# Rotation squares and sine products on VectorE instead of Pool, a bound matmul of 128 rows, and a new static order

### What is the reference?

```python
Q = apply_rope(split_heads(x @ Wq.T)); K = apply_rope(split_heads(x @ Wk.T)); V = split_heads(x @ Wv.T)
#   apply_rope(t) = t * cos + swap_pairs(t) * sin;  16 heads of 64, 2048 positions, width 1024
probs = softmax(where(causal, Q @ K.T / 8, -inf))
x = layernorm(x + (probs @ V) @ Wo.T)
bw = mean(|w|, axis=1) * sign(w)                      # for w1 and w2
h = gelu(x @ bw1.T + b1);  x = layernorm(x + h @ bw2.T + b2)
```

### What does the change do?

The square and the sine product keep their operands and waits and go from Pool's program to VectorE's. The bound matmul multiplies 128 rows instead of 64; rows 64 to 127 of its right operand are zeros. The planner gets other durations, looks 5 steps further ahead for Q and K (`QD`), keeps 1200 ns between the end of a reduction and its B unit and 500 ns between the squares and their N unit (`SLACK`), counts no mode switch for B, and models a port that Pool operations and some VectorE operations take in turns (`LOCKS`, `port`). So the order of all engines is a new one.

```diff
-MM = 222.0
+MM = 220.0
-QD = 20
+QD = 25
+SLACK = {"B": 1200, "N": 500}
 NS = {
-    "qk_evict": 610, "rope_cos": 600, "rope": 500, "n_reduce": 1400, "n_bound": 950, "v_evict": 610,
+    "qk_evict": 620, "rope_cos": 340, "rope": 345, "n_reduce": 1000, "n_bound": 640, "v_evict": 620,
...
-    "square": 1080, "rope_sin": 1200, "n_root": 1300, "att": 1260, "ln_root": 1010, "ln_out": 3500,
+    "square": 345, "rope_sin": 340, "n_root": 950, "att": 1240, "ln_root": 1010, "ln_out": 3500,
...
+LOCKS = ("rope_cos", "rope", "square", "rope_sin", "w1_abs", "w2_abs", "n_bound", "n_reduce")
...
         key, ns, size = it[4:7]
         self.events.append((t, len(self.events), key))
+        if e == "POOL" and size is None or e == "DVE" and key[0] in LOCKS:
+            if key[0] in ("n_bound", "n_reduce"):
+                ns = max(ns, self.port + 200 - t)
+            else:
+                ns += max(0, self.port - t)
+            self.port = t + ns
         self.free[e] = t + ns
...
-        return max(ended[x] for x in need)
+        return max(ended[x] for x in need) + SLACK.get(k, 0)
...
-        self.to_mode({"N": 32, "B": 65}.get(u[0], 128))
+        self.to_mode({"N": 32}.get(u[0], 128))
...
-            job("POOL", "square", (u,), [("qk_evict", u), sq], 2)
-            job("POOL", "rope_sin", (u,), [("swap", u)], 3)
+            job("DVE", "square", (u,), [("qk_evict", u), sq], 2)
+            job("DVE", "rope_sin", (u,), [("swap", u)], 2)
...
-    onesb = small("onesb", [64, 128], BF16)
+    onesb = small("onesb", [128, 128], BF16)
...
-    nrhs = [cols[0:64, 60:62].bitcast(BF16), cols[0:64, 70:72].bitcast(BF16)]
+    nrhs = [cols[:, 60:62].bitcast(BF16), cols[:, 70:72].bitcast(BF16)]
...
     def pool_prog(e):
         e.memset(onesb, 1.0).then_inc(SEM["v_one"], 1)
+        for rhs in nrhs:
+            e.memset(rhs, 0.0).then_inc(SEM["v_one"], 1)
...
     def dve_prog(e):
...
+            elif what == "square":
+                i = qk_no[ev[1]]
+                e.wait_ge(SEM["raw_ev"], i + 1)
+                if i >= 4:
+                    e.wait_ge(SEM["fill_done"], units[("N",) + qk_units[i - 4][1:]] + 1)
+                e.tensor_tensor(sqb[i % 4], raw[i % 5], raw[i % 5], ALU.mult).then_inc(
+                    SEM["square"], 1)
+            elif what == "rope_sin":
...
+                e.wait_ge(SEM["swap%d" % (i % 5)], 64 * (i // 5 + 1))
+                e.tensor_tensor(swp[i % 5], swp[i % 5], sinb[:, b * 512:(b + 1) * 512],
+                                ALU.mult).then_inc(SEM["rope_sin"], 1)
...
-                e.tensor_scalar(nrhs[i % 2], sel4, nmax, None, ALU.mult).then_inc(
+                e.tensor_scalar(nrhs[i % 2][0:64, :], sel4, nmax, None, ALU.mult).then_inc(
```

More of the change, by code:

```diff
@@ L60 @@
 NS = {
-    "qk_evict": 610, "rope_cos": 600, "rope": 500, "n_reduce": 1400, "n_bound": 950, "v_evict": 610,
-    "num": 1400, "w1_abs": 3050, "w2_abs": 1300, "w2_sum": 2330, "a_evict": 160, "z_evict": 650,
+    "qk_evict": 620, "rope_cos": 340, "rope": 345, "n_reduce": 1000, "n_bound": 640, "v_evict": 620,
+    "num": 1410, "w1_abs": 2550, "w2_abs": 1220, "w2_sum": 2330, "a_evict": 160, "z_evict": 650,
     "w_add": 1450, "ln_mean": 200, "ln_norm": 750, "t_evict": 620, "f_mul": 1230, "f_add": 1180,
     "f_stat": 1700, "f_norm": 740, "den": 2130, "w1_sign": 950, "w2_sign": 950, "gelu": 770,
-    "square": 1080, "rope_sin": 1200, "n_root": 1300, "att": 1260, "ln_root": 1010, "ln_out": 3500,
+    "square": 345, "rope_sin": 340, "n_root": 950, "att": 1240, "ln_root": 1010, "ln_out": 3500,
     "f_root": 920,
 }
+LOCKS = ("rope_cos", "rope", "square", "rope_sin", "w1_abs", "w2_abs", "n_bound", "n_reduce")
 EVICT = {"Q": "qk_evict", "K": "qk_evict", "V": "v_evict", "N": "n_reduce", "B": "n_bound", "A": "a_evict",
@@ L80, in __init__ @@
         self.made, self.fifo = 0, {}
-        self.wire = 0.0
+        self.wire = self.port = 0.0
         self.t, self.mode = 0.0, 128
@@ L818, in pool_prog @@
         e.memset(mhalf, -0.5).then_inc(SEM["v_one"], 1)
-        e.wait_ge(SEM["v_one"], 5)
+        e.wait_ge(SEM["v_one"], 7)
         n_wv = 0
@@ L841, in pool_prog @@
                 e.dma_start(out=wo, in_=wop).then_inc(SEM["wo_ld"], 16)
[L842 to L856, removed]
             elif what == "n_root":
@@ L1141, in dve_prog @@
                 e.tensor_copy(raw[i % 5], bank(u)).then_inc(SEM["raw_ev"], 1)
+            elif what == "square":
[6 more added lines that the diff above has]
+            elif what == "rope_sin":
+                i = qk_no[ev[1]]
+                b = ev[1][2]
+                if ev[1][1] == 0 and b < 2:
+                    e.wait_ge(SEM["c_sin%d" % b], 16)
+                e.wait_ge(SEM["swap%d" % (i % 5)], 64 * (i // 5 + 1))
+                e.tensor_tensor(swp[i % 5], swp[i % 5], sinb[:, b * 512:(b + 1) * 512],
+                                ALU.mult).then_inc(SEM["rope_sin"], 1)
             elif what == "rope_cos":
```

### What does the profiler show before the change?

How to read it: one execution, slowest core, us unless ns; L and a number is a source line. 1 busy time by engine, 2 the same in 40 slices (tenths; PEclk the granted TensorE clock), 3 DMA queues, 4 the chain that set the end, 5 groups by cost and what they waited for, 6 DMA issues and landing times.

```text
span 2089.2 us, 33082 instructions; the slowest of 8 cores (2070.8 to 2089.2 us)
## 1 busy us (share of the span) xinstructions
PE 1918.4 (92%) x9732; PEld 825.6 (40%) x9732; DVE 955.6 (46%) x1444; ACT 978.8 (47%) x1154; POOL 724.0 (35%) x725
## 2 busy tenths in 40 slices
PE   5889998888988899779799999999999999999998
PEld 2333333333333333233234444444444444444443
DVE  3566666866557756475342232423314133231203
ACT  1567786877867788677773022030211303122130
POOL 2444455655448667584432110211102112020000
PEclk8999999999999999899899999999999999999999
DMA  8241323246233323531332121222212122120201
GB/s 135 66 99 54 81 77 90 80 93 149 76 98 83 97 75 90 149 85 47 131 117 93 61 81 54 99 71 71 91 42 101 61 81 81 51 73 22 78 1 61
DMA packets 86555, 169.52 MB, mean 81 GB/s; under 512 B 14448, under 2 KB 55664, under 8 KB 84720
## 3 DMA queue, kind: packets, MB, share of 16 engines
q1 hardware_dynamic: 79904, 144.32, 21.0%
q0 software_dynamic: 6480, 23.07, 6.6%
HBM read 127.49 MB, written 46.14 MB: 83 GB/s over the span
## 4 chain that ended last, share of the span: by engine, by line
PE 69%; issue 8%; DMA 6%; DVE 6%; ACT 4%; SPq 3%; POOL 2%; DVEq 0%; ACTq 0%; POOLq 0%
PE psS L1037 21%; PE psP L1062 19%; PE psP L1020 6%; PE psF L934 5%; PE psF L971 5%; PE psS L996 5%; DMA AR<-AR 4%; ACT AR L1084 3%; PE psF L942 3%; SPq L727 3%; PE psF L1062 3%; PE psS L1005 1%; DVE AR L1141 1%; DVE AR L1208 1%; DMA AR<-w2p 1%
## 5 line engine op out<-in xcount | busy, mean ns | idle before, releaser
L1084 ACT ACTIVATE AR<-psS,cols 128x1024 bf16<-128x1024 f32 (+3 forms) x640 | 599.8, 982 | 253.3 <-PE psS L996 130.8
L1123 ACT ACTIVATE AR<-psS,b1s,a 128x512 bf16<-128x512 f32 x256 | 198.9, 777 | 731.5 <-PE psS L1037 731.5
L1037 PE MATMUL psS<-AR 128*128 128x512 bf16 x2048 | 458.0, 379 | 0.1
L1062 PE MATMUL psP<-AR 128*128 128x512 fp8e4 x1792 | 391.3, 379 | 0.2 <-DVE AR L1298 0.2
L934 PE MATMUL psF<-AR 128*128 128x512 bf16 x1024 | 271.9, 392 | 43.7 <-DMA AR<-wkp 16.7
L1020 PE MATMUL psP<-AR 128*128 128x512 bf16 (+3 forms) x1280 | 300.4, 359 | 0.1
L1037 PEld LDWEIGHTS psS<-AR 128*128 128x128 fp8e4 x2048 | 198.0, 98 | 228.9 <-issue 0.8
L1062 PEld LDWEIGHTS psP<-AR 128*128 128x128 bf16 x1792 | 174.5, 98 | 212.7 <-issue 5.4
L996 PE MATMUL psS<-AR 64*128 64x512 bf16 (+3 forms) x1280 | 205.6, 361 | 54.1 <-ACT AR L1084 44.4
L908 POOL TENSOR_SCALAR AR<-AR 128x1 f32<-128x1 f32 x32 | 7.0, 219 | 630.5 <-DVE AR L1316 630.5
L1298 DVE TENSOR_TENSOR AR<-psP,AR 128x1024 f32<-128x1024 f32 x28 | 34.3, 1224 | 384.9 <-PE psP L1062 384.9
(11 more groups left out here) (71 smaller groups left out, 1581.6 us busy)
## 6 DMA issues: line engine op xcount, KB each, us to landing
AR<-AR SPq DMA_DIRECT2D x512, 32.0 KB, 1.9
AR<-w1p SPq DMA_DIRECT2D x32, 512.0 KB, 4.4
AR<-w2p SPq DMA_DIRECT2D x32, 512.0 KB, 3.9
AR<-xs SPq DMA_DIRECT2D x32, 512.0 KB, 4.0
x_d<-AR SPq DMA_DIRECT2D x32, 512.0 KB, 2.6
AR<-x_d SPq DMA_DIRECT2D x32, 512.0 KB, 3.3
y<-AR SPq DMA_DIRECT2D x32, 512.0 KB, 2.6
AR<-xp POOLq DMA_DIRECT2D x8, 1024.0 KB, 11.0
```

Of the source, the lines that this page charges most:

```text
L1037: mm = e.matmul(psS[:, (fc % 4) * 512:(fc % 4 + 1) * 512], bw1[:, dc, fc * 128:(fc + 1) * 128], src[:, :, dc, :], start=(dc == 0), stop=(d ...
L1062: mm = e.matmul(ps[:, hf * 512:(hf + 1) * 512], h_fm[c][:, j * 128:(j + 1) * 128], bw2[c // 8][:, c % 8, hf * 512:(hf + 1) * 512], start=( ...
L1084: e.activation(pt[n % NPT].rearrange("p (e q) -> p e q", q=512)[:, :, c0:512], psS[:, o:o + 1024].rearrange("p (e q) -> p e q", q=512)[:, ...
L1123: e.activation(h_fm[fc], psS[:, (fc % 4) * 512:(fc % 4 + 1) * 512], AF.Gelu, bias=b1s[:, fc:fc + 1], scale=a1[:, fc:fc + 1]).then_inc(SEM[ ...
```

### How fast was the old version?

| | before |
|---|---|
| time, median of 3 | 2088.68 us (2087.03 to 2090.0) |
| profiled execution | 2090.76 us, span 2089.2 us |
| TensorE matmul busy | 1918.4 us, 92% |
| VectorE / ScalarE / Pool busy | 955.6 / 978.8 / 724.0 us |
| 500 to 700 us: TensorE / VectorE / ScalarE / Pool busy, of 200 | 176.40 / 128.58 / 152.31 / 117.76 us, clock 0.97 |
| 1300 to 1500 us, the same | 199.83 / 67.33 / 35.05 / 35.75 us, clock 1.00 |
| Pool squares (L847), 128 | 153.3 us, mean 1200 ns |
| Pool sine products (L855), 128 | 164.7 us, mean 1290 ns |
| VectorE cosine products (L1149), 128 | 93.6 us, mean 735 ns |

### Faster or slower?

New time over old: 0.9849, so faster.

The changed kernel takes 2057.37 us (median of 4, 2055.62 to 2058.83) against 2089.09 us; the ratio is 0.9849, 95% interval 0.9832 to 0.9866, or 32 us less. The spans of the profiled executions are 2057.2 and 2089.2 us. The gain comes from the attention stage: the last scores start at 1057.4 us instead of 1089.1 us.

A forecast was written before the change was run, and what follows sets the result against it. TensorE's waits on its fixed instruction list in the attention stage were taken as the bound. Gains of 28, 7, 7 and 6 us sum to 48 us, less 8 for ScalarE, giving 2049 us, range 2022 to 2080.

The forecast's parts named there:

- Where the gain had to come from, the attention stage: First 1110 us: the whole gain arises here, since the feed-forward stage keeps TensorE full and its waits are untouched.
- The largest avoidable wait: Attention stage: TensorE's bound matmul waits for VectorE's norm reduction, 35.8 us in 15 waits; 28 us expected to go.
- The cause named for that wait: VectorE's rotation add takes 2.30 us beside a long Pool operation, 0.42 alone, making everything behind it late.
- The three waits: TensorE in attention: the bound wait falls by 28 us, the bank wait by 7, the square wait by 7.
- The effect on VectorE itself: VectorE gains 256 operations, about 108 us; rotation products give back some 72 us; busy time about 990 us, no limit.
- The bank wait behind the bound products: TensorE in attention: a fill waits 12.1 us for a bank behind the bound products; 7 us expected to go.
- The square's wait: TensorE in attention: the norm matmul waits 8.6 us for Pool's square; 7 us expected to go.
- The 6 us for the padded matmul: Bound matmul on TensorE: no more change of the array's row shape, 64 times some 0.1 us, an estimate.
- The part that ScalarE would take back: Attention scores: ScalarE's exponentials already hold them for 44.4 us and receive part of the gain, 8 us taken off.
- The way to the other side: In-order VectorE: sine products waiting for swaps hold up evictions, TensorE waits longer for banks; about 2105 us, slower 0.09.

The follow-up runs named there:

- a second order of the changed kernel: The changed kernel planned anew with 222 instead of 220 ns for a matmul and nothing else: 2055.79 us, ratio 0.9831 to the kernel before.

### Why was the prediction right about the time and wrong about the source?

The measured 2057.37 us lies in the range of 2022 to 2080 us, 8 us above the forecast of 2049 us, and the direction is right. The main cause of the gain is the new static order that the planner writes, and not the move of the two products to VectorE. With all of the new planner and the padding, but the products left on Pool, the kernel takes 2048.14 us, ratio 0.9791. With the move alone, in the old order, it takes 2099.22 us, ratio 1.0040. With the new order kept and the two products put back on Pool, each at its place, the ratio is 0.9927, about half of the gain, though that order was planned for VectorE.

- Where the gain had to come from, the attention stage: right. The last scores start 31.7 us earlier (1057.4 instead of 1089.1 us), nearly all of the 32 us.
- The largest avoidable wait, the bound matmul for the norm reduction: right. 28 us were expected to go; it fell by 31.5 us, from 35.8 to 4.3 us. The forecast gave a reason that held beside the one that did not: the new list starts a bound at least 1.2 us later after its operand. Two distances in the planner alone, 1200 ns before a bound and 500 ns before a norm unit, bring the wait to 2.7 us and the time to a ratio of 0.9908.
- The cause named for that wait: wrong in the main. The prediction traced it to Pool, beside which an addition of the rotation takes 2.30 us instead of 0.42. With the move alone that addition's mean falls from 728 to 472 ns, and the bound matmul waits 38.5 us, more than the 35.8 us before. The longest single wait, 9.4 us, is not Pool's: VectorE stood idle until a swap transfer landed, with the reduction behind it in its list. Over the eight cores, such hold-ups by transfers make up 6.0 to 9.6 us of the bound's wait before and 10.5 to 16.5 us with the move alone; the rest of the wait falls by about 3 us only. The bound matmul started on average 0.76 us behind its operand, which left little room for a delay, and the operand did not come earlier with the move alone (2.28 us after the norm matmuls, 2.26 before). In the changed kernel the bound starts 2.42 us behind an operand that is ready after 1.98 us.
- What the waits add up to: too much, and made good by luck. The three waits were to fall by 42 us, less 8 us that ScalarE would take back. All waits of TensorE together fell by 19.7 us (155.9 to 136.2 us). The forecast came near because TensorE's matmul busy time also fell, by 11.1 us (1918.4 to 1907.3 us), for which it had no term. Why the same matmuls took less time was not tested.
- The effect on VectorE itself: the total nearly right, by misses that cancel. Its busy time rose to 981.0 us, 990 forecast. The two products added 126.5 us, not 108, and the cosine product and the addition gave back 55.5 us, not 72. That alone would be 71 us more; the total rose by 25 us, because other VectorE work became shorter too: the three magnitude operations on the weights fell from 132.2 to 113.9 us. The cosine product's mean fell from 735 to 551 ns and not to 450, as Pool's other work still stands beside it. The hold-up fits the Trainium skill, "SBUF — State Buffer", section "Who interferes with whom": a VectorE instruction with two inputs from SBUF, the on-chip memory, contends with a Pool instruction that reads SBUF, and the port pair that they share is an exclusive lock. The trace agrees: an addition that starts at 614.38 us, inside a Pool operation from 613.90 to 616.41 us, ends at 616.68 us.
- The bank wait behind the bound products, expected to fall by 7 us: it did not. Its 12.1 us became 16.1 us in three rows, and a wait for banks that the norm reduction had not yet read came up beside it, 6.9 us. The square's wait fell by 7.4 us, as forecast (7).
- The 6 us for the padded matmul: wrong. No run shows the 0.1 us for each that the term was made of. By itself the padding gives a ratio of 1.0006 (0.9994 to 1.0018). The Trainium skill, "TensorEngine Tiling (Array Packing)", section "Key Properties", says that a change of the tiling mode drains the engine. The trace shows 13 us less idle time ahead of these weight loads (62.6 to 49.4 us), but the kernel is no faster.
- The part that ScalarE would take back: right in kind. Scores wait 48.8 us for the exponentials instead of 44.4 us; with the distances left out it is 54.0 us, and with the products on Pool 59.5 us.
- The way to the other side, a sine product that waits for its swap and holds up copies out of the banks: real, and outweighed. With the move alone VectorE waits for swap transfers ahead of the rotation's products for 78.4 us instead of 66.3, and two of the rows in which a bank waits for a copy go from 13.1 to 19.9 us; that kernel is 0.4% slower.

Of the planner's parts, new durations with the port model give 0.90% alone (ratio 0.9910), the distances 0.92% (0.9908), and the longer look-ahead nothing (1.0009). They don't add in every combination: taken out of the changed kernel, the distances cost nothing measurable (0.9855 against 0.9849). Which of the single durations or the port rule matters was not separated.

### What carries over to other kernels?

Where a planner fixes the order of an in-order engine, ask of each long wait whether the operand is late or the consumer is placed too early. A kernel with the old order and only the faster operand, and one with only a distance in the planner, answer that in two runs. Before a late operand is put down to a slow neighbour, look at what its engine did just before: here the longest wait was an engine that stood idle behind a transfer. When a change moves work and plans anew, time the new plan without the move, planned for the old engines: here it was the faster kernel by 0.6%, and by 0.4% against a second order of the changed kernel.

### What did the runs show of the hardware?

A swap transfer of 32 KB lands 1.9 us after its issue in the median of the kernel before, but in a stretch in which larger loads run beside it, from 835 to 863 us, the median of twelve is 14.3 us. That the loads delay them is likely, but was not tested. It is the stretch of the longest bound wait. Windows of the kernel before there: busy times of TensorE, its weight loads, VectorE, ScalarE and Pool, then the granted clock of TensorE, the share of the DMA engines (1 is all of them busy) and GB/s:

```profile
850.00:855.00 5.00, 3.79 (x28) 1.49 (x24) 0.00 (x0) 2.96 (x4) 1.29 (x2) 1.00 0.89 200
855.00:860.00 5.00, 0.00 (x0) 0.00 (x0) 0.00 (x0) 0.00 (x0) 0.00 (x0) 0.61 1.06 300
860.00:863.00 3.00, 0.00 (x0) 0.00 (x0) 1.04 (x3) 0.00 (x0) 1.17 (x1) 0.50 1.02 335
863.00:870.00 7.00, 6.50 (x23) 1.97 (x23) 4.74 (x11) 4.12 (x5) 4.42 (x6) 0.52 0.10 28
870.00:875.00 5.00, 4.95 (x27) 1.75 (x25) 4.01 (x8) 4.24 (x4) 3.10 (x4) 1.00 0.19 56
```

The clock falls after TensorE has stood idle, from 1.00 (2.4 GHz) to 0.50 (1.2 GHz), and it is still at 0.52 from 863 to 870 us, where TensorE works again: 23 matmuls fill 6.50 us there, and 27, of mixed sizes as well, 4.95 us right after at 1.00. A wait can so cost more than its own length. A stretch with shorter idle pieces shows a lower clock too, and the next one does not:

```profile
600.00:625.00 25.00, 18.16 (x92) 6.62 (x91) 12.15 (x17) 14.05 (x16) 11.37 (x13) 0.86 0.57 132
625.00:650.00 25.00, 21.95 (x118) 7.78 (x118) 21.07 (x30) 20.48 (x24) 22.89 (x18) 1.00 0.32 90
```

The mean clock therefore has to be read beside the time of close kernels. The cores of one execution spread with it: in the changed kernel

```profile
core 0: 2035.9 us, clock 0.981
...
core 5: 2057.2 us, clock 0.973
```

which is 21 us for 0.008 of clock, although all cores run the same list. The kernel with the new plan and Pool's products was at 0.982 to 0.988 on its cores and 2031.0 to 2046.3 us. At a clock of 0.983 its core took 2043.2 us, where a core of the changed kernel took 2036.7 us. With the move alone, the cores at 0.973 took 2084.6 and 2085.4 us; the cores of before at 0.974 took 2084.6, 2088.7 and 2089.2 us, but the others of the moved kernel were at 0.968 to 0.972. So what the move costs shows in these profiles as a lower granted clock and not as a longer time at the same clock. Longer idle time and a lower clock come together here, and which of them comes first was not tried.
